# Phase one of a recurrent layer with a mixture of experts: one measurement of each row for both normalisations, choice of experts a chunk later, one-hot products all on ScalarE

### Which function is being tuned?

```python
xn = _layernorm(x)                          # (x - mean) / sqrt(var + 1e-5)
# recurrent layer on xn
mu = mean(xn); var = mean(square(xn - mu))
h0 = (xn - mu) * rsqrt(var + EPS) * norm_w + norm_b
proj = einsum('bld,pd->blp', h0, x_proj_w)   # delta_r (128), B (64), C (64)
delta = softplus(delta_r @ dt_proj_w.T + dt_proj_b)
# scan over 2048 steps: h = exp(delta*A)*h + delta*B*h0 ; y = sum_n h*C
s = (y + h0 * D_param) @ out_proj_w.T
# experts on xn: 16 routed (best 2 by sigmoid(xn @ wa)), 2 shared
g = silu(xn + shared + routed)
return x + s * g
```

### Which lines change?

norms is split. measure(c, p) takes one set of statistics from the row of x; POOL makes two sums, var + eps and var * (1 + eps) + eps * eps, and one power of both; norms(c, p) then applies both factors to x itself, since (xn - mean(xn)) / sqrt(var(xn) + eps) = (x - mean) / sqrt(var * (1 + eps) + eps^2). DVE's order becomes measure(c+2), choose(c), norms(c+2), deltas(c), keep_c(c+1). The buffer of x is reloaded only after the second normalisation. PE waits for cc_done only before the last of the four groups of x transposes. All four one-hot matrices are scaled on ACT, where POOL did two.

```diff
--- before.py
+++ after.py
@@ -245,7 +245,7 @@
         consts = (xpw_sb, xpw), (dtw_sb, dtw), (wa_sb, wa), (cols_sb, cols), (A, a_log), (eye_sb, eye), (iota_sb, iota)
         later_consts = ((ow_sb, ow), (eb_sb, eb), (eb2_sb, eb2), (tri_sb, tri), (mask_sb, mask), (tokid_sb, tokid),
                         *((swd[e], ew[E + e, :, 2 * G * F:].rearrange("p (k d) -> p k d", k=FT)) for e in range(SH)))
-        nhalf = sb("nhalf", [P, TS])
+        nhalf = sb("nhalf", [P, 2, TS])
 
         wgu = sb("wgu", [P, 2, G, F])
         wd = sb("wd", [P, FT, DIM]), xpw_sb[:].rearrange("p g r -> p (g r)").rearrange("p (k d) -> p k d", k=FT)
@@ -259,8 +259,8 @@
         zT = sb("zT", [P, G, T])
         stats = sb("stats", [P, TS, 6])
         mv = sb("mv", [P, TS, 2])
-        veps = sb("veps", [P, TS])
-        rstd = sb("rstd", [P, TS])
+        veps = sb("veps", [P, 2, TS])
+        rstd = sb("rstd", [P, 2, TS])
         drT, bcT = drbc[:, 0, :], drbc[:, 1, :]
         cc = sb("cc", [P, TILES, NS])
         sp = sb("sp", [P, G, T])
@@ -375,7 +375,6 @@
         row_done = sem("row_done")
         col_done = sem("col_done")
         col_tok_act = sem("col_tok_act")
-        col_tok_pool = sem("col_tok_pool")
         w_done = sem("w_done")
         be_done = sem("be_done")
 
@@ -441,6 +440,7 @@
                 sp.wait_ge(p1_norm, c * 2 + 1)
                 sp.dma_start(xn_v[c], n_b[p][:]).then_inc(p1_out[p], 16)
                 if more:
+                    sp.wait_ge(p1_norm, c * 2 + 2)
                     sp.dma_start(x_b[p], x_v[c + 2]).then_inc(x_in[p], 16)
 
             def store_x(c, p):
@@ -639,10 +639,11 @@
         def _(pool):
             pool.wait_ge(dve_const, 1)
 
-            with pool.Fori(0, CHUNKS * 2) as r:
-                wait_alone(pool, p1_stats, r + 1)
-                pool.tensor_scalar(veps[:], mv[:, :, 1], EPS, None, ALU.add).then_inc(p1_add, 1)
-                pool.wait_ge(p1_add, r + 1)
+            with pool.Fori(0, CHUNKS) as c:
+                wait_alone(pool, p1_stats, c + 1)
+                pool.tensor_scalar(veps[:, 0], mv[:, :, 1], EPS, None, ALU.add).then_inc(p1_add, 1)
+                pool.tensor_scalar(veps[:, 1], mv[:, :, 1], 1.0 + EPS, EPS * EPS, ALU.mult, ALU.add).then_inc(p1_add, 1)
+                wait_alone(pool, p1_add, c * 2 + 2)
                 pool.tensor_tensor(rstd[:], veps[:], nhalf[:], ALU.pow).then_inc(p1_rstd, 1)
 
             def gather(v):
@@ -650,12 +651,6 @@
                 pool.indirect_dma_start(xg[:], None, xn_dram, bass.IndirectOffsetOnAxis(tok_sb[:, v:v + 1], 0))\
                     .then_inc(xg_in, 16)
 
-            for i in range(2, 4):
-                pool.wait_ge(later_in, 16 * len(later_consts))
-                pool.wait_ge(col_done, i + 1)
-                at = slice((i - 2) * HT, (i - 1) * HT)
-                pool.tensor_tensor(cols_at[i], cols_at[i], tokid_sb[:, at].unsqueeze(2).to_broadcast([P, HT, COLS]),
-                                   ALU.mult).then_inc(col_tok_pool, 1)
             for p in range(2):
                 pool.wait_ge(p1_out[p], CHUNKS // 2 * 16 + HEAD)
                 pool.wait_ge(du_out[p], CHUNKS * 16 + HEAD)
@@ -791,11 +786,11 @@
             softplus(CHUNKS - 1, 1)
 
             act.wait_ge(later_in, 16 * len(later_consts))
-            for i in range(2):
+            for i in range(len(cols_at)):
                 act.wait_ge(col_done, i + 1)
                 for t in range(HT):
                     op = act.activation(cols_at[i][:, t, :], cols_at[i][:, t, :], ACT.Copy,
-                                        scale=tokid_sb[:, i * HT + t:i * HT + t + 1])
+                                        scale=tokid_sb[:, i % 2 * HT + t:i % 2 * HT + t + 1])
                 op.then_inc(col_tok_act, 1)
             act.wait_ge(dve_const, 4)
 
@@ -933,27 +928,27 @@
             dve.wait_ge(dve_const, 4)
 
 
-            def norms(c, p, first=False):
+            def measure(c, p):
                 wait_alone(dve, x_in[p], (c - p) * 8 + 16)
-                for r, (src, dst) in enumerate(((x_b[p], n_b[p]), (n_b[p], h_b[p]))):
-                    for s in range(TS):
-                        last = dve.bn_stats(stats[:, s, :], src[:, s, :])
-                    last.then_inc(p1_bn, 1)
-                    wait_alone(dve, p1_bn, c * 2 + r + 1)
-                    for s in range(TS):
-                        last = dve.bn_aggr(mv[:, s, :], stats[:, s, :])
-                    last.then_inc(p1_stats, 1)
-                    dve.wait_ge(p1_rstd, c * 2 + r + 1)
+                for s in range(TS):
+                    last = dve.bn_stats(stats[:, s, :], x_b[p][:, s, :])
+                last.then_inc(p1_bn, 1)
+                wait_alone(dve, p1_bn, c + 1)
+                for s in range(TS):
+                    last = dve.bn_aggr(mv[:, s, :], stats[:, s, :])
+                last.then_inc(p1_stats, 1)
+
+            def norms(c, p):
+                dve.wait_ge(p1_rstd, c + 1)
+                for r, dst in enumerate((n_b[p], h_b[p])):
                     if r == 0:
                         dve.wait_ge(p1_out[p], (c - p) * 8 + HEAD)
 
                     dve.wait_ge(p1_tr, c * (2 * G) - (G if r == 0 else 0) + G)
                     for s in range(TS):
-                        last = dve.tensor_scalar(dst[:, s, :], src[:, s, :], mv[:, s, 0:1], rstd[:, s:s + 1],
+                        last = dve.tensor_scalar(dst[:, s, :], x_b[p][:, s, :], mv[:, s, 0:1], rstd[:, r, s:s + 1],
                                                  ALU.subtract, ALU.mult)
                     last.then_inc(p1_norm, 1)
-                    if r == 0:
-                        wait_alone(dve, p1_norm, c * 2 + 1)
 
             def keep_c(c):
                 dve.wait_ge(p1_pe, c * 4 + 4)
@@ -998,15 +993,17 @@
                 link(dve.tensor_tensor(Osum[:, at, :], O[0][:, at, :], O[1][:, at, :], ALU.add))
 
             dve.wait_ge(const_in, 16 * len(consts))
-            norms(0, 0)
-            norms(1, 1)
+            for c in range(2):
+                measure(c, c)
+                norms(c, c)
             keep_c(0)
-            choose(0)
             for c in range(CHUNKS - 2):
+                measure(c + 2, c % 2)
+                choose(c)
                 norms(c + 2, c % 2)
                 deltas(c, c % 2)
                 keep_c(c + 1)
-                choose(c + 1)
+            choose(CHUNKS - 2)
             deltas(CHUNKS - 2, 0)
             choose(CHUNKS - 1)
             dve.sem_inc(picked, 1)
@@ -1183,10 +1180,11 @@
                     pe.wait_ge(p1_norm, c * 2 + r + 1)
                     if r == 0:
                         pe.wait_ge(p1_act, c * 3 + 3)
-                        pe.wait_ge(cc_done, c + 1)
                     else:
                         pe.wait_ge(relu_done, c * G + G)
                     for g in range(G):
+                        if r == 0 and g == G - 1:
+                            pe.wait_ge(cc_done, c + 1)
                         for s in range(TS):
                             last = pe.transpose(banks[g][:, s * P:(s + 1) * P], src[:, s, g * P:(g + 1) * P], eye_sb[:])
                         last.then_inc(p1_tr, 1)
@@ -1258,10 +1256,7 @@
                     i, t = divmod(k, HT)
                     if t == 0:
                         pe.wait_ge(row_done, i + 1)
-                        if i < 2:
-                            pe.wait_ge(col_tok_act, i + 1)
-                        else:
-                            pe.wait_ge(col_tok_pool, i - 1)
+                        pe.wait_ge(col_tok_act, i + 1)
                     op = pe.matmul(ffn[:, 0:COLS], row_at[i][:, t, :], cols_at[i][:, t, :], start=(k == 0), stop=last)
                 elif kind == "w":
                     pe.wait_ge(w_done, 1)
```

### Where does the old version spend its time?

How to read it: one execution, slowest core, us unless ns; L and a number is a source line. 1 busy time by engine, 2 the same in 40 slices (tenths; PEclk the granted TensorE clock), 3 DMA queues, 4 the chain that set the end, 5 groups by cost and what they waited for, 6 DMA issues and landing times.

```text
span 3334.9 us, 54601 instructions
## 1 busy us (share of the span) xinstructions
PE 2970.3 (89%) x18212; PEld 2164.4 (65%) x18212; DVE 3076.1 (92%) x3083; ACT 2734.8 (82%) x4795; POOL 2645.1 (79%) x1286
## 2 busy tenths in 40 slices
PE   7948889998999999999999999999999999989960
PEld 5637666676667767776776667776677667667640
DVE  5889999998999989999999899999999899879876
ACT  5858888898889888988888888988889888888851
POOL 1138878898889878987889888988889888878775
PEclk8969999999999999999999999999999999999985
DMA  5653323433344433533443334443353334434379
GB/s 198 246 199 108 101 80 108 161 102 108 115 145 143 127 102 127 168 108 105 124 161 123 107 113 143 150 129 98 123 177 108 111 109 152 145 119 131 99 256 356
DMA packets 188838, 465.47 MB, mean 140 GB/s; under 512 B 19757, under 2 KB 20269, under 8 KB 184339
## 3 DMA queue, kind: packets, MB, share of 16 engines
q1 hardware_dynamic: 177043, 424.29, 39.0%
q0 software_dynamic: 11520, 37.76, 3.4%
HBM read 383.32 MB, written 78.65 MB: 139 GB/s over the span
## 4 chain that ended last, share of the span: by engine, by line
PE 55%; DVE 19%; issue 10%; ACT 8%; DMA 4%; POOL 4%; SPq 1%; DVEq 0%; POOLq 0%; ACTq 0%
DVE h L1100 13%; PE hT L1325 13%; PE hT L1331 9%; PE FP L1280 7%; PE FP L1300 5%; PE hT L1347 5%; PE FP L1331 4%; ACT ch L865 4%; PE FP L1307 3%; PE FP L1294 2%; PE FP L1278 2%; POOL dbx L665 2%; PE FP L1289 2%; DVE yacc L1110 2%; ACT dA L859 1%
## 5 line engine op out<-in xcount | busy, mean ns | idle before, releaser
L665 POOL TENSOR_TENSOR dbx<-spl,bbc 128x1024 f32<-128x1024 f32 x1024 | 2405.3, 2368 | 414.0 <-DVE h L1100 393.1
L1100 DVE TENSOR_TENSOR_SCAN h<-dA,state,dbx 128x512 f32<-128x512 f32 x2048 | 2472.9, 1263 | 80.0 <-ACT dA L859 73.7
L859 ACT ACTIVATE dA<-sp,A 128x512 f32<-128x512 f32 x2048 | 1406.3, 688 | 233.3 <-DVE h L1100 227.0
L865 ACT ACTIVATE ch<-hT,cc 128x512 f32<-128x512 f32 x1536 | 1042.5, 679 | 151.5 <-PE hT L1325 67.8
L1325 PE MATMUL hT<-eye_sb,h 128*128 128x128 f32 x6144 | 939.6, 276 | 40.0 <-ACT ch L865 31.7
L1325 PEld LDWEIGHTS hT<-eye_sb,h 128*128 128x128 f32 x6144 | 725.8, 141 | 262.4 <-ACT ch L865 209.8
L1331 PEld LDWEIGHTS hT<-eye_sb,ch 128*128 128x128 f32 x4096 | 471.7, 142 | 364.5 <-ACT ch L865 183.1
L1331 PE MATMUL hT<-eye_sb,ch 128*128 128x128 f32 x4096 | 574.9, 278 | 97.1 <-ACT ch L865 96.3
L1110 DVE SCALAR_TENSOR_TENSOR yacc<-hT,cc,yacc 128x512 f32<-128x512 f32 x504 | 371.7, 738 | 57.0 <-PE hT L1325 55.8
L1347 PE MATMUL hT<-eye_sb,h 128*128 128x128 f32 x2048 | 348.2, 280 | 51.5 <-DVE h L1100 46.7
L1280 PE MATMUL FP<-wgu,xgT 128*128 128x512 f32 x640 | 319.9, 602 | 0.0
(11 more groups left out here) (209 smaller groups left out, 2027.3 us busy)
## 6 DMA issues: line engine op xcount, KB each, us to landing
bbc<-bt_scratch SPq DMA_DIRECT2D x512, 256.0 KB, 3.8
wgu<-in_ew SPq DMA_DIRECT2D x160, 512.0 KB, 3.8
wd<-in_ew SPq DMA_DIRECT2D x40, 512.0 KB, 3.9
xpw_sb<-in_ew SPq DMA_DIRECT2D x40, 512.0 KB, 3.9
y_scratch<-yo SPq DMA_DIRECT2D x80, 256.0 KB, 4.6
h<-in_x SPq DMA_DIRECT2D x8, 1024.0 KB, 9.4
spl<-u_scratch SPq DMA_DIRECT2D x32, 256.0 KB, 3.7
sp<-d_scratch SPq DMA_DIRECT2D x32, 256.0 KB, 3.7
```

Source lines behind the costliest of these rows:

```text
L665: pool.tensor_tensor(dbx[:, k % 2, at, :], spl[:, at, :], bbc[:, k, :].unsqueeze(1).to_broadcast([P, 2, T]), ALU.mult).then_inc(dbx_done, 1)
L859: act.activation(dA[g % 2][:], sp[:, g, :], ACT.Exp, scale=A[:, g, n % NS:n % NS + 1])\
L865: act.activation(ch[:, s - 1, :], hT[0 if s == 3 else s - 1][:], ACT.Copy, scale=cc[:, c * TS + s, q:q + 1]).then_inc(ch_done, 1)
L1100: dve.tensor_tensor_scan(h[:, n % 2, g, :], dA[g % 2][:], dbx[:, n % 2, g, :], state[:, g, begin:begin + 1], ALU.mult, ALU.add).then_inc(s ...
```

### What were the times without the change?

| | before |
|---|---|
| time, median of 3 runs | 3341.81 us |
| profiled execution: its own time | 3336.7 us |
| profiled execution: span | 3334.9 us |
| DVE busy, whole span | 3076.1 us (92%) |
| PE busy, whole span | 2970.3 us (89%) |
| ACT busy, whole span | 2734.8 us (82%) |
| POOL busy, whole span | 2645.1 us (79%) |

### What happened to the run time?

Run time went down by 0.55%.

| | before | after |
|---|---|---|
| time, median of 5 runs | 3341.5 us (3338.02 to 3345.17) | 3322.58 us (3318.79 to 3323.89) |
| ratio | 1 | 0.9945, 95% interval 0.9934 to 0.9957 |
| profiled execution: its own time, span | 3336.7, 3334.9 us | 3318.79, 3316.9 us |
| first scan starts | 238.85 us | 218.34 us |
| from first scan to the end of the span | 3096.05 us | 3098.56 us |

The kernel became 18.9 us faster. In the profiled pair everything was won before the first scan (20.5 us); the rest of the span, whose code is unchanged, took 2.5 us more.

The account below looks back on a forecast made before the run. VectorE was taken to hold PE up in phase one, with the scan's 512 steps unchanged. Gains of 17 + 4.6 + 1 + 1, about 23 us, gave 3318 us, 8 times in 10 between 3310 and 3329.

Parts of the forecast that it names:

- The 4.6 us of second measuring and the 1.65 us of waiting for the power go: Phase one, each chunk: 4.6 us goes, most of 1.65 us is hidden; VectorE needs about 16 us, PE runs without gaps.
- PE takes 18.8 us a chunk instead of 21.6 us: Phase one, six chunks: PE's chunks take 18.8 us, not 18.0, for ScalarE's copies and relus; 2.8 us each, 17 us gained.
- The second transposes of chunk 0 start 4.6 us earlier: Chunk 0 of phase one: its second transposes start 4.6 us earlier, a gain of 4.6 us in the sum.
- The last chunk gains 1 us: Last chunk of phase one: only 1 us gained, since the previous chunk's delta and the last choice still follow the softplus.
- The stretch before the first scan, now with 64 scalings on ScalarE: Behind phase one: ScalarE scales for 16.4 us instead of 8.2; first scan at 237.9 against 238.85, within 1 us either way.
- The way to the other side: Phase one: PE finds another equal wait, and 8.2 us of scaling lands before the first scan; 3350 us, slower given 0.03.

### Why was the prediction right, and where its sum was not?

The direction and the size held: 3318 us was forecast, between 3310 and 3329, so 23 us of gain, and 3322.6 us was measured, 18.9 us of gain. The main cause is the one that was named: VectorE's cycle in phase one, 21.7 us a chunk, was longer than PE's own work, and the change took it below. PE's idle time in the six chunks behind chunk 0 fell from 13.5 to 0.7 us while its busy time stayed (116.6 and 118.1 us). Measuring once, with the choice, the wait for C and the one-hot matrices left as before, gave 18.7 us (95% interval about 13 to 24 us), where the whole change gave 18.9 us.

- **The 4.6 us of second measuring and the 1.65 us of waiting for the power go, VectorE then needs about 16 us a chunk, and PE runs its chunks back to back.** Right. The two normalisations start 1.84 us apart instead of 6.49, and it is now VectorE that waits for PE, 22.0 us between 48 and 158 us: 3.9 us of most 20.1 us chunks, so its own cycle is 16.2 us. But the two savings are not needed together. The single measurement alone gave 18.7 us, the later choice alone 9.7 us, and all but the single measurement 13.5 us. They do not add up, because VectorE has only to get some 2 us a chunk quicker; what it saves beyond that turns into its own waiting. (The 13.5 and the 18.7 us do not rank the two halves: in the profiled executions the former kernel reached its first scan 2.1 us earlier than the latter, and lost it in the unchanged part behind.)
- **PE takes 18.8 us a chunk instead of 21.6 us, so 2.8 us for each of six chunks, 17 us.** This is the term that was mis-sized: the chunks came 19.8 us apart, and six of them gave 11.2 us (12.9 us in a second kernel whose code is the same up to there, at 19.5 us a chunk). The forecast's 18.8 us stood on 18.0 us read from one chunk that PE worked at full clock from end to end. In the changed kernel a chunk took 18.4 us at full clock, once, and 20.1 us in the others, because PE's granted clock was at half for some 3 us at the beginning of the wide products (8.8 us instead of 7.1 us for 16 of them). The same slow stretches were there before (the wide products that began at 118.8 us took 8.8 us too), where they cost nothing, since PE waited for VectorE anyway. Over all six chunks PE had been busy 116.6 us before, 19.4 us each; from that number, at that clock, the gain could not be more than 13.5 us.
- **The second transposes of chunk 0 start 4.6 us earlier.** They started 2.2 us earlier, at 21.0 instead of 23.2, because the first ones started 1.07 us later (the power of two factors takes 1.75 us instead of 1.04, and there is a second sum before it) and the second ones now queue behind them. Chunk 1 nevertheless began 9.6 us earlier in the profiled execution. Of this, 4.9 us was the clock of that one execution: another kernel with the same code up to there began chunk 1 at 41.9 instead of 37.1, with its wide products in part at half clock (9.99 us instead of 7.11). That leaves 4.7 us, and the kernel before had bad luck of its own: two kernels that also measure twice in chunk 0 began chunk 1 at 42.4 and 42.6, and one at 47.6, where it began at 46.6 (the first two without the wait for C in front, which is 0.7 us). Executions of the same code lie up to 5 us apart here on both sides. An estimate from the means, with 0.7 us added where that wait is missing: 45.1 us for the four kernels that measure twice, 40.9 us for the three that measure once with the same order of PE's work. So the change gave chunk 0 some 4 us, which two profiled executions cannot show.
- **The last chunk gains 1 us.** It gained nothing: from its first transpose to the rank products (PE's first products of the ranking of rows by expert) it took 24.05 us before and 24.24 us after. VectorE's path through the softplus, the last choice and the weights still ends it, and a faster PE only waits there for the last copy of C (3.98 us).
- **The stretch before the first scan, now with 64 scalings on ScalarE, neither costs nor gains more than 1 us.** Right. With two one-hot matrices back on GpSimd it was 1.0 us longer. Two things stand against each other: without GpSimd's products VectorE makes its row matrices in 2.3 us instead of 4.4 us, and ScalarE, with 16.4 us of scaling instead of 8.2 us, becomes the one the first scan waits for (5.37 us). The ranking between the last chunk and this stretch took 1.1 us more (13.6 us instead of 12.5 us from the rank products to the last delta), of which 0.8 us is a rank product at half clock.
- **The way to the other side, that PE finds another wait of the same length (the reload of x, or ScalarE).** It did not. No wait for the reload of x, now released later, shows between 48 and 180 us, and ScalarE held PE up once, by 0.2 us.

The terms as measured in the profiled pair: 9.6 + 11.2 - 0.2 - 1.1 + 1.0 = 20.5 us up to the first scan, less 2.5 us of scatter behind it. That this pair comes near the forecast sum of 23 us is in part luck: chunk 0's 9.6 us, some 5 us of them the clock of that execution, made up for what the six chunks fell short. The measured times, 18.9 us apart, carry less of that luck, and there the shortfall of 4 us shows; the six chunks alone fell 6 us short.

### What carries over to other kernels?

When one engine sets the pace and another waits for it, the gain of relieving the first ends where the second's own work begins. Take that limit from the waiting engine's busy time over the whole stretch, slow clock and all, and not from its best chunk. Several ways of relieving it overlap: here one gave all of the gain alone and another half of it, and moving the wait itself to a later instruction gave nothing. Before moving work of one engine to a later place, find out what it covers on another: 32 narrow products put behind the wide ones cost 25 us, of which 17 us was PE waiting for ScalarE, mostly for copies that had been hidden under them, and 8 us was PE slower at its work. And where two profiled executions of the same code lie 5 us apart in one stretch, do not read a gain of that size from one pair.

### What did the runs show of the hardware?

- PE's granted clock fell to half while the trace shows PE busy without a gap. In the changed kernel's chunk from 77.24 us PE was busy 20.0 of 20.1 us; the 32 narrow products (16 columns each) began at 81.2, and between 86.2 and 87.7 the clock was 0.50. PE's windows (stretch, length, busy, clock, DMA share, GB/s):

```profile
81.24:83.24 2.00, 2.00 (x18) 1.00 1.03 338
83.24:84.74 1.50, 1.50 (x16) 1.00 1.01 339
84.74:86.24 1.50, 1.50 (x5) 0.79 1.00 382
86.24:87.74 1.50, 1.50 (x3) 0.50 0.13 49
87.74:89.24 1.50, 1.50 (x4) 0.58 0.00 0
89.24:91.24 2.00, 2.00 (x6) 1.00 0.00 0
```

  In the chunk from 97.33 us, with the same instructions, it did not fall. The Trainium skill, "TensorE: Matmul & The Clock Gate", section "HAM oscillation — how this bites in real kernels", describes the fall as the work of gaps in which PE is idle; here the trace shows none, so the measurement decides. (The ends of products are modelled in the trace, so what PE did between two narrow products, which start 0.11 us apart, is not seen.) What brought it down stays open. In chunk 0 of the kernel before there was such a gap, 2.8 us before 23.2, and from 25.7 to 37.0 the clock was 0.50.
- That clock is worth several us by itself: the same instructions of chunk 0 took 19.3 us in one kernel's profiled execution and 24.2 us in another's.
- GpSimd's elementwise power took 1.04 us for 4 values in each partition and 1.75 us for 8, against 0.23 us for its addition of 4.
- VectorE's product of 128 x 2048 took 4.44 us while GpSimd multiplied and 2.29 us otherwise. The Trainium skill, "SBUF — State Buffer", section "Who interferes with whom", says that a VectorE instruction with two inputs in SBUF contends with a GpSimd instruction that reads there. The trace agrees.
